# Audio tower on one core: one fewer summed row on TensorE, one more on GpSimd and VectorE, in the symmetric products of the pseudo-inverse

**Trace summary.** The page is one execution under the profiler, slowest core; times in us unless marked ns, Lnnn a source line. Parts: engine busy times, 40 slices in busy tenths (PEclk is TensorE's granted clock), DMA queues, the critical chain, the costliest instruction groups (busy, mean ns, idle before and its releaser), DMA issues. The chain is left out here.

```text
span 873.3 us, 11965 instructions
## 1 busy us (share of the span) xinstructions
PE 757.3 (87%) x4308; PEld 578.2 (66%) x4308; DVE 624.9 (72%) x1373; ACT 329.4 (38%) x562; POOL 314.7 (36%) x365
## 2 busy tenths in 40 slices
PE   0099999999998999999899898787888887899997
PEld 0055565656565655665565678677888886899977
DVE  7965778786788675456556568998888888462387
ACT  0054473436643565453332124022333321245433
POOL 1332313133133123212000037457777885247301
PEclk9997987998899989997898899899999999989999
DMA  2430520024000600000000430000000000200000
GB/s 74 85 88 1 102 53 1 1 47 106 1 1 12 130 1 1 1 1 0 1 1 2 171 165 1 1 1 1 1 1 1 1 2 0 82 1 1 1 1 28
DMA packets 23424, 25.50 MB, mean 29 GB/s; under 512 B 17370, under 2 KB 21530, under 8 KB 22442
## 3 DMA queue, kind: packets, MB, share of 16 engines
q1 hardware_dynamic: 23096, 24.17, 11.1%
q10 hardware_dynamic: 270, 0.58, 0.3%
HBM read 21.05 MB, written 3.66 MB: 28 GB/s over the span
## 5 line engine op out<-in xcount | busy, mean ns | idle before, releaser
L521 POOL TENSOR_TENSOR diff<-h 128x400 f32<-128x400 f32 x112 | 98.4, 901 | 280.1 <-ACT h L661 169.2
L607 PEld LDWEIGHTS ps<-averager,sq 128*100 128x100 f32 (+2 forms) x1024 | 105.3, 174 | 35.6 <-ACT sq L656 20.2
L607 PE MATMUL ps<-averager,sq 128*100 128x1 f32 (+2 forms) x1024 | 102.6, 227 | 9.6 <-ACT sq L656 9.4
L567 PE MATMUL ps<-h,w 128*128 128x400 f32 x224 | 108.1, 610 | 1.9 <-ACT h L635 1.1
L760 DVE TENSOR_TENSOR h<-ps,shared 128x800 f32<-128x800 f32 x56 | 55.4, 989 | 65.5 <-PE ps L576 65.5
L656 ACT ACTIVATE sq<-h 128x800 f32<-128x800 f32 (+1 forms) x58 | 50.1, 864 | 118.2 <-DVE h L760 111.0
L1103 PE MATMUL pt<-for_pe,ident 128*128 128x156 f32 (+2 forms) x420 | 70.1, 328 | 24.8 <-DVE for_pe L1302 24.8
L576 PE MATMUL ps<-diff,w 128*128 128x400 f32 x224 | 91.5, 530 | 0.0
L795 DVE TENSOR_TENSOR h<-h,ps 128x400 f32<-128x400 f32 (+1 forms) x116 | 61.5, 560 | 33.4 <-PE ps L626 33.0
L1103 PEld LDWEIGHTS pt<-for_pe,ident 128*128 128x128 f32 x420 | 63.7, 204 | 30.1 <-DVE for_pe L1302 27.7
L635 ACT ACTIVATE h<-ps,lnp 128x800 f32<-128x800 f32 x64 | 63.7, 1013 | 39.5 <-PE ps L540 39.4
(11 more groups left out here) (302 smaller groups left out, 1357.5 us busy)
## 6 DMA issues: line engine op xcount, KB each, us to landing
late<-windows_dram SPq DMA_DIRECT2D x18, 375.0 KB, 8.1
gate_w<-in_gate_w SPq DMA_DIRECT2D x1, 3456.0 KB, 11.5
up_w<-in_up_w SPq DMA_DIRECT2D x1, 3456.0 KB, 19.0
windows_dram<-parts SPq DMA_DIRECT2D x9, 250.0 KB, 5.5
acts<-in_down_w SPq DMA_DIRECT2D x1, 1728.0 KB, 9.0
late<-windows_dram SPq DMA_DIRECT2D x18, 93.8 KB, 4.8
w<-in_w SPq DMA_DIRECT2D x1, 1024.0 KB, 6.0
xs<-in_x SPq DMA_DIRECT2D x4, 252.5 KB, 3.7
```

Of the source, the lines that this page charges most:

```text
L521: pool.tensor_tensor(to[:, rows, :], here[:, rows, :], behind[:, rows, :], ALU.subtract).then_inc(diff_ready, 1)
L567: pe.matmul(out[:, c, :, :], w[:, L.first_tap + 1, :], plane(l, s, p, 1, slice(c, L.pos, 2)), start=True, stop=False)
L607: mm = pe.matmul(var_ps[0:L.w, at:at + 1], sq[:, square_of[r, l, s, p // 2] % 2, p % 2, q * L.w:(q + 1) * L.w], averager[:, 0:1], start=Tr ...
```

**Timings so far.**

| | us |
|---|---|
| median of 3 runs | 875.67 (874.26 to 878.14) |
| the profiled execution's own time | 875.06 |
| its span in the trace | 873.3 |
| TensorE busy | 757.3 (87%) |
| VectorE busy | 624.9 (72%) |
| ScalarE busy | 329.4 (38%) |
| GpSimd busy | 314.7 (36%) |
| granted TensorE clock, mean | 0.928 |

**Task.**

```python
def moore_penrose_iter_pinv(x, iters=6):
    abs_x = jnp.abs(x)
    col = abs_x.sum(axis=-1)
    row = abs_x.sum(axis=-2)
    z = jnp.swapaxes(x, -1, -2) / (jnp.max(col) * jnp.max(row))
    I = jnp.eye(x.shape[-1], dtype=x.dtype)
    for _ in range(iters):
        xz = x @ z
        z = 0.25 * z @ (13.0 * I - xz @ (15.0 * I - xz @ (7.0 * I - xz)))
    return z
...
attn2 = jax.nn.softmax(sim2, axis=-1)
attn2_inv = moore_penrose_iter_pinv(attn2, PINV_ITERS)
out = attn1 @ (attn2_inv @ (attn3 @ v))
```

**Change tried.** Three rows on TensorE, ten on GpSimd and VectorE.

In all three symmetric products TensorE's second batch holds row 2 alone, and row 3 goes to GpSimd (the products) and VectorE (the sum over 13 terms). The width of a row in a batch is counted from the batch's first row, so rows 0 and 1 keep 78 sums each, and row 2 has 66 now, where rows 2 and 3 had 66 each. GpSimd's new row 3 has 60 sums, thus 780 products per partition. ScalarE brings one row of the operand (row 2) to PSUM for the later batch, not two.

```diff
@@ -1003,9 +1003,9 @@
-            first = lambda i: i // FULL * FULL if i < 2 * FULL else i
+            first = lambda i: 0 if i < FULL else i
             spread = lambda x, i: x.unsqueeze(2).broadcast_to([P, HL, R - first(i), R])
-            return RowSums(R, lambda i: HL * (R - first(i)), [[0, 1], [2, 3]], [], [], [4, 5, 6, 7, 8, 9, 10, 11, 12],
+            return RowSums(R, lambda i: HL * (R - first(i)), [[0, 1], [2]], [], [], [3, 4, 5, 6, 7, 8, 9, 10, 11, 12],
                            lambda i: spread(near(i), i), lambda i: spread(a[:, :, i, :], i),
@@ -1224,7 +1224,7 @@
                     act.wait_ge(row_done, at.reduced)
                     act.wait_ge(copied, at.copied)
-                    bring([bank(2, n)], FULL, FULL, x[:, :, FULL:2 * FULL, :])
+                    bring([bank(2, n)], 1, 1, x[:, :, FULL:FULL + 1, :])
```

**Effect.** Change in run time: +1.2%.

The kernel after the change takes 886.83 us (median, 885.39 to 888.83), the kernel before 875.95 us in the same series (874.26 to 878.14). The ratio is 1.0125, with a 95% interval of 1.0089 to 1.0161: slower by 8 to 14 us. Every ratio here, those of the experiments too, is formed from the fast executions alone, without one of the kernel before that took 1444.59 us, and differs a little from the quotient of the medians. The profiled execution of after took 886.82 us, with a span of 884.9 us.

A forecast was written before the change was run, and what follows sets the result against it. GpSimd's serial rows were to end closings and squarings: +14 us, less some 2.7 us of hidden clock delays and 0.5 us in the outer product, plus 1 us of new clock delays, giving 887 us, range 881 to 893.

The forecast's parts named there:

- What ends a product: Closings and squarings: TensorE's second batch ends them before, with GpSimd 1.16 and 1.56 us from doing so; the added row falls there.
- The new row: GpSimd's added row of 780 products was estimated at 1.75 us, all in series with its other rows.
- What TensorE saves: Removing half the columns of TensorE's second batch and one VectorE product was taken to save a few tenths at most.
- Its lighter load: In closings and squarings VectorE has caught up with GpSimd before the end, so less VectorE work gives nothing back.
- the gross term: Six closings each 1.4 us later and six squarings each 1.0 us later: +14 us.
- the tail behind GpSimd: After GpSimd's last row: about 0.3 us of summing and mirroring, then two block copies of 0.5 us; 0.8 us together.
- The clock: In two products with lowered-clock first batches, some 2.7 us of delays become hidden; longer TensorE waits add 1 us.
- The outer product: Here VectorE ends last, so the change may gain 0.5 us.
- The sum: All terms together: +11 to +12 us, giving 887 us.
- The way in which it was to end not slower: GpSimd's rows run faster by a quarter, TensorE still ends products, 872 us; faster by over 0.5% had chance 0.03.

**Why the prediction came out right, and which of its terms were off.**

The main cause of the measured slowdown is GpSimd's serial chain of rows. (A closing and a squaring are the two kinds of 13 x 13 product, six each, that with one outer product follow one another.) GpSimd multiplied nine rows in 8.38 us of a closing and 7.98 us of a squaring and ended only 1.2 to 1.6 us before the product did. The tenth row takes it to 10.05 and 9.62 us, so that GpSimd and what follows it end eight of the twelve. The other four still end with TensorE, whose first batch ran under a lowered clock there, 0.4 to 1.2 us later than the eight.

With only this GpSimd row added to the kernel before, as a product that nobody reads, and TensorE left at four rows and VectorE at nine, a closing grew by 1.18 us and a squaring by 0.82 us, and the kernel took 1.0168 times as long (1.0098 to 1.0238). With row 3 left out of every product, so that of the change only TensorE's lighter share and VectorE's one multiplication less remain, the kernel took 873.61 us against 876.77 us. In the profiled executions the thirteen products took 12.04 us more with the first of these edits and 3.44 us less with the second, together 8.6 us; with the whole change they took 8.75 us more. The kernel with the whole change took 886.83 us, 1.0125 times before. With seven more unused matmuls ahead of each squaring and closing, which took TensorE's granted clock in the stretch of the products from 0.95 to 1.00, a closing and a squaring stayed as long as with the change alone, so the clock is not the cause.

- **What ends a product.** The prediction said that TensorE's second batch did before, and that GpSimd's rows would after. Right at full clock: in a closing before, ScalarE's two copies waited 0.37 us for TensorE; after, they start 1.3 us after TensorE has ended (0.9 us in a squaring). In the four products with a lowered clock they still waited 0.3 to 1.1 us for TensorE.
- **The new row.** 1.75 us was the estimate, from the step between rows of 624 and 702 elements; 1.70 us (squaring) and 1.74 us (closing) were measured, and the chain grew by 1.64 and 1.67 us. As the Trainium skill has it on its page "GPSIMD Engine Reference", section 3.1, an elementwise operation with two inputs costs GpSimd about 2.6 cycles of 1.2 GHz an element; an estimate by that page is 1.69 us for 780 elements, and the trace agrees. For GpSimd's shortest row, 78 elements, the same estimate is 0.17 us and the trace has 0.32 to 0.36 us, so the figure serves here for the long rows only.
- **What TensorE saves.** "A few tenths at most" was right: 0.2 us in each product with row 3 left out altogether. Its batch of 66 columns takes 3.01 us, the one of 132 took 3.09, with 26 records in both, 0.116 and 0.119 us each; the rest comes from ScalarE's copies, 0.37 instead of 0.52 us. The Trainium skill, "TensorE: Matmul & The Clock Gate", section "LDWEIGHTS (loading the stationary operand)", has the loading of weights cost by their own columns, P / 1.2 ns; for the identity's 128 columns an estimate by it is 107 ns. The trace is near to that: the 26 loads of this batch took 3.02 us before and 3.00 us after, 0.116 and 0.115 us each. That these loads are what keeps the batch at 3.0 us is likely, but no run shows it.
- **VectorE.** Its lighter load was to give nothing back in a closing or a squaring. Right: it waited for GpSimd 42 times in the products after the change, 11.1 us in all.
- **The size of the gross term, the step that was off.** The prediction had 1.4 us in a closing and 1.0 us in a squaring, 14 us in all. Measured at full clock were 1.06 and 0.68 us, 10.4 us in all. Two things were too large in it: the tail behind GpSimd was taken as 0.8 us, with the copies as long as before, and measured 0.54 us in a closing (659.80 to 660.34 us) and 0.58 us in a squaring, as the copies became 0.15 us shorter and start 0.1 us before the mirror ahead of them has ended; and the chain grew by up to 0.1 us less than the estimated 1.75.
- **The clock.** Of the delays by a lowered clock that the kernel before had, 2.7 us were to be hidden, and 1 us of new ones was to be added, net -1.7 us. There were two such products before and four after, and the net was -1.0 us: the first squaring and one closing had it in both, and there 0.9 and 1.3 us were hidden, 2.2 us in all; the two new ones cost 0.4 and 0.8 us. A lowered first batch takes 5.39 instead of 3.71 us, 1.68 more; of this 0.4 us reach the end of a closing now, and 0.8 to 1.2 us that of a squaring (1.2 us in the first, where TensorE starts 0.4 us later than in the others). So not even a closing hides the delay whole.
- **The outer product.** 0.5 us of gain was expected, 0.67 us was measured.
- **The sum.** By these the products grew by 8.75 us in the profiled executions and not by the 11 to 12 us of the prediction. The time of 887 us was met because 2.85 us more lie outside the products, of which 1.95 us lie ahead of them, where nothing was changed. The start of the products moved by up to 4.3 us from kernel to kernel in six profiles, and eighteen other executions of the kernel before took 871 to 882 us. Both go with the granted TensorE clock: the start is later the lower the clock of 300 to 500 us was (577.39 us at 0.86 with the change, 575.44 us at 0.88 before, 573.19 us at 0.91 with the added unused matmuls), and the shortest executions of the kernel before (871.28 and 871.76 us) had means of 0.933 and 0.935, the longest (881.85 us) 0.920. Why the same work gets another clock from one execution to the next stays open. So that part of the agreement is luck.

The way in which it was to end not slower, that GpSimd's rows would run a quarter faster once VectorE multiplies one row less, did not happen: a row of 702 elements took 1.55 to 1.60 us after the change and 1.55 to 1.59 us before.

**What to carry to other kernels.**

When a job is split over engines that all have to end before the next one starts, read how far each is from the end before work is moved: GpSimd was busy 36% of the whole span and looked free, but within a product it ended 1.2 to 1.6 us before the end, and a row of 1.7 us doesn't fit into that. Look also at what has to follow the engine that will be last; here ScalarE's order had put two copies behind it that could have run 1.3 us earlier. With them moved ahead of the last mirrors an undisturbed product was 0.3 us shorter, though no gain in the kernel's time could be shown. And TensorE's batch, whose count of matmuls stayed the same, was hardly shorter with half the columns: the engine that gave up work gained 0.08 us.

**What the runs showed of the hardware that was not expected.**

- Halving the streamed columns of a float32 matmul against a 128 x 128 identity, from 132 to 66, changed a batch of 26 records from 3.09 to 3.01 us.
- A GpSimd elementwise product of 78 float32 elements per partition took 0.32 to 0.37 us and one of 702 took 1.55 to 1.60 us, before and after the change. An estimate from these rows is some 0.2 us for each operation and 2.0 ns for each element.
- After the change TensorE's clock fell at first batches that followed waits of 1.89 to 2.76 us (granted 0.68 of full speed on the mean of one such stretch of 5.3 us, so partly the lower level of 1.2 GHz and partly 2.4 GHz), but not at others after equal waits; with seven more unused matmuls ahead of each batch, waits before the batches of 0.3 to 1.2 us were left and the granted clock was 1.00 in the whole stretch.
